# Attention stage of a three-part decoder layer: projections, normalisations and V placed at other score rounds, filler matmuls cut

## The diff under test

The tables move steps. The inner layer (PE steps 8 to 12 of "middle"), the normalisations (VectorE steps 13 to 15, and 8 and 9 of "first"), the turn of its result (PE 16) and the K and Q projections (18 to 22) come some rounds or part of a round earlier. V of the second attention, with its copy on VectorE, leaves "middle" and stands at rounds 3, 4 and 6 of that attention itself. The low part of the second maxima (VectorE "own" 1) goes from 11.5 to 8.8, its transfer (SP "own" 1) from 11 to 9. `FILL_START` goes from 7 fills a pair of batches to none, `FILL_FIRST` from 16 to 7.

```diff
--- before.py
+++ after.py
@@ -557,29 +557,30 @@
 
 
 FIRST, MIDDLE, LAST, TAIL = 16, 27, 10, 4
+V_STEP = 5
 ROUNDS = (H // 4) * T
 SWAP = ROUNDS
 END = 2 * ROUNDS
 AT_PE = {
-    "own": {0: 5.25, 1: 9.75, 2: 12.85, 3: 14.1, 4: 16.2},
+    "own": {0: 5.25, 1: 9.75, 2: 12.85, 3: 14.1, 4: 16.6, 5: 3.5, 6: 4.5},
     "tail": {0: 0, 2: 0},
-    "middle": {0: 0, 2: 0.5, 3: 0.75, 6: 1.5, 8: 4.75, 9: 6.25, 11: 8.75, 12: 9.75, 16: 16.7, 18: 16.7, 19: 16.95, 21: 16.95, 22: 16.95, 24: 16.95, 25: 16.95},
-    "last": {0: 0, 2: 0.25, 3: 2.25, 6: 7.25, 8: 14.7},
-    "first": {0: 2.5, 2: 3, 3: 4.25, 4: 5.75, 5: 6, 6: 8.25, 7: 10.75, 10: 15.45, 12: 16.95, 13: 16.95},
+    "middle": {0: 0, 2: 0.5, 3: 0.75, 6: 1.5, 8: 2.5, 9: 3.25, 11: 5.5, 12: 6.5, 16: 14.5, 18: 16.2, 19: 16.3, 21: 16.4, 22: 16.5},
+    "last": {0: 0, 2: 0.25, 3: 2.25, 6: 7.25, 8: 12.7},
+    "first": {0: 2.5, 2: 3, 3: 4.25, 4: 5.75, 5: 6, 6: 6.75, 7: 7.5, 10: 14.5, 12: 15.5, 13: 16.1},
 }
 AT_ACT = {
     "own": {0: 5.75, 1: 8.5},
     "tail": {},
-    "middle": {1: 0, 7: 2, 10: 7.25, 17: 14.95, 20: 16.45, 23: 16.95},
+    "middle": {1: 0, 7: 2, 10: 4.25, 17: 14.5, 20: 16.2, 23: 16.4},
     "last": {1: 0, 7: 7.5},
-    "first": {1: 1, 3: 4.75, 5: 6.25, 11: 15.45, 14: 16.95},
+    "first": {1: 1, 3: 4.75, 5: 6.25, 11: 14.5, 14: 16.1},
 }
 AT_DVE = {
-    "own": {0: 5, 1: 11.5, 2: 15.45, 3: 15.7, 4: 16.95},
+    "own": {0: 5, 1: 8.8, 2: 10, 3: 13, 4: 16.9, 5: 6.5},
     "tail": {1: 0, 3: 0},
-    "middle": {4: 0, 5: 0.25, 13: 12.2, 14: 14.45, 15: 16.2, 20: 16.7, 23: 16.95, 26: 16.95},
-    "last": {4: 1.75, 5: 4.75, 9: 16.7},
-    "first": {3: 5.75, 8: 11.5, 9: 12.25, 14: 16.95},
+    "middle": {4: 0, 5: 0.25, 13: 8.5, 14: 9, 15: 11, 20: 16.2, 23: 16.4},
+    "last": {4: 1.75, 5: 4.75, 9: 12.8},
+    "first": {3: 5.75, 8: 8.5, 9: 9.5, 14: 16.1},
 }
 AT_POOL = {
     "own": {},
@@ -589,7 +590,7 @@
     "first": {0: 4.75, 8: 8.7, 9: 16.95},
 }
 AT_SP = {
-    "own": {0: 1.5, 1: 11},
+    "own": {0: 1.5, 1: 9},
     "tail": {},
     "middle": {4: 0, 20: 11.7, 23: 13.95, 26: 16.45},
     "last": {5: 8.95},
@@ -597,8 +598,8 @@
 }
 
 FILL_TAIL = ((3, 2), (2, 3))
-FILL_START = ((1, 3), (0, 3))
-FILL_FIRST = ((5, 3), (3, 5))
+FILL_START = ((0, 0), (0, 0))
+FILL_FIRST = ((5, 1), (1, 0))
 FILL_SECOND = {1: 1, 2: 1, 3: 3}
 
 
@@ -1026,6 +1027,13 @@
             def own(i, l, a, n):
                 if n < HALVES:
                     turn_maxima(i, l, a, n)
+                elif n >= V_STEP:
+                    if a == 1:
+                        pe.wait_ge(k_lo[l].s, k_lo[l].at(i, 1))
+                        t = n - V_STEP
+                        last = by_token(l, th, W_VB, pD[l], t)
+                        if t == T - 1:
+                            last.then_inc(mm_v[l].s, 1)
                 else:
                     values(i, l, a, n - HALVES)
 
@@ -1138,12 +1146,6 @@
                     by_feature(l, W_QB, pT[l], 0, False)
                 elif n == 22:
                     by_feature(l, W_QB, pT[l], 1, False).then_inc(mm_q[l].s, 1)
-                elif n == 24:
-
-                    pe.wait_ge(k_lo[l].s, k_lo[l].at(i, 1))
-                    by_token(l, th, W_VB, pD[l], 0)
-                elif n == 25:
-                    by_token(l, th, W_VB, pD[l], 1).then_inc(mm_v[l].s, 1)
 
             def last(i, l, n):
                 if n == 0:
@@ -1370,6 +1372,13 @@
             def own(i, l, a, n):
                 if n < HALVES:
                     maxima_lo(i, l, a, n)
+                elif n == V_STEP:
+                    if a == 1:
+                        dve.wait_ge(mm_v[l].s, mm_v[l].at(i, 1))
+                        dve.tensor_tensor(va[l][:, :, :, 0:HD],
+                                          pD[l][:, :].rearrange("p (t h d) -> p t h d", t=T, h=H),
+                                          rows[:, R_BV, :].rearrange("p (h d) -> p h d", h=H).unsqueeze(1
+                                              ).to_broadcast([P, T, H, HD]), AD).then_inc(va_b[l].s, 1)
                 else:
                     context(i, l, a, n - HALVES)
 
@@ -1440,12 +1449,6 @@
                     heads_lo(i, l, 1, pD, k_hi, 1, k_lo0, k_lo)
                 elif n == 23:
                     heads_lo(i, l, 0, pT, q_hi, 1, q_lo0, q_lo)
-                elif n == 26:
-                    dve.wait_ge(mm_v[l].s, mm_v[l].at(i, 1))
-                    dve.tensor_tensor(va[l][:, :, :, 0:HD],
-                                      pD[l][:, :].rearrange("p (t h d) -> p t h d", t=T, h=H),
-                                      rows[:, R_BV, :].rearrange("p (h d) -> p h d", h=H).unsqueeze(1
-                                          ).to_broadcast([P, T, H, HD]), AD).then_inc(va_b[l].s, 1)
 
             def last(i, l, n):
                 if n == 4:
```

## What the kernel has to compute

```python
def _L0_xattn_ref(...):            # first attention, K and V from ctx + pos, Q from x + pos
    qh = (q @ Wq.T)...; kh = (k @ Wk.T)...; vh = (v @ Wv.T)...
    attn = softmax(qh kh^T / sqrt(HD)); attn_out = (attn vh) @ Wo.T
    x = _layer_norm(attn_out + q, ln1_g, ln1_b)
    ff = relu(x @ W1.T + b1) @ W2.T + b2          # the inner layer
    return _layer_norm(ff + x, ln2_g, ln2_b)

def _mha(x, wi, bi, wo, bo):       # second attention, Q, K, V from x
    q, k, v = split(x @ wi.T + bi)
    return softmax(q k^T / sqrt(hd)) v @ wo.T + bo

x = _layernorm(x + _L0_attn_ref(x, ...))
x = _layernorm(x + _L0_xattn_ref(ctx, ctx, x, ...))
attn_out = _mha(x, ...); x = _layernorm(x + attn_out); moe_out = _hier_moe(x, ...)
```

## The kernel as it stood

| | before |
|---|---|
| median of 3 runs | 824.83 us (824.42 to 829.65) |
| profiled execution: its own time, its span | 824.36 us, 822.5 us |
| granted TensorE clock, mean | 0.942 |
| TensorE busy | 690.9 us (84%) |
| VectorE busy | 481.8 us (59%) |
| ScalarE busy | 282.8 us (34%) |
| attention stage 390 to 470 us: TensorE, VectorE, ScalarE busy of 80 us | 75.37, 45.56, 26.29 us |
| the same stretch, granted clock | 1.00 |
| waits of TensorE 150 to 630 us: for exponentials, maxima | 7.3 us (15 times), 4.5 us (9 times) |

### Profiler output for the unedited kernel

The page is one execution under the profiler, slowest core; times in us unless marked ns, Lnnn a source line. Parts: engine busy times, 40 slices in busy tenths (PEclk is TensorE's granted clock), DMA queues, the critical chain, the costliest instruction groups (busy, mean ns, idle before and its releaser), DMA issues. The chain is left out here.

```text
span 822.5 us, 13385 instructions
## 1 busy us (share of the span) xinstructions
PE 690.9 (84%) x4702; PEld 492.1 (60%) x4702; DVE 481.8 (59%) x1261; ACT 282.8 (34%) x467; POOL 183.3 (22%) x205
## 2 busy tenths in 40 slices
PE   5862469998999999899998999999899797699990
PEld 4750356565666656566665656666565555598870
DVE  2996335738366473846738465563846634577774
ACT  2110114233242423325243241524324041476661
POOL 0000531111220111122011220201211000467754
PEclk9995659999999999999999999999999978799996
DMA  2390842251522325042240605233040503622200
GB/s 90 103 322 11 290 69 60 60 95 36 90 53 52 72 48 109 23 90 53 53 98 22 129 2 90 54 66 65 2 90 2 91 15 128 214 64 93 95 25 10
DMA packets 56775, 64.50 MB, mean 78 GB/s; under 512 B 7390, under 2 KB 50115, under 8 KB 56456
## 3 DMA queue, kind: packets, MB, share of 16 engines
q1 hardware_dynamic: 43256, 44.92, 22.8%
q10 hardware_dynamic: 10512, 10.62, 5.8%
q0 software_dynamic: 2944, 8.13, 3.1%
HBM read 29.56 MB, written 9.31 MB: 47 GB/s over the span
## 5 line engine op out<-in xcount | busy, mean ns | idle before, releaser
L1362 DVE TENSOR_REDUCE a_nmax<-wide 128x4 f32<-128x1024 f32 x128 | 150.4, 1213 | 42.6 <-PE wide L982 41.9
L856 POOL TENSOR_TENSOR a_rstd<-a_var,nhalf 128x2 f32<-128x2 f32 x40 | 27.9, 696 | 468.4 <-DVE a_var L1327 468.4
L1213 ACT ACTIVATE a_E<-wide 128x1024 f32<-128x1024 f32 x128 | 124.4, 1019 | 22.8 <-PE wide L982 22.3
L1186 ACT ACTIVATE a_th<-bank 128x512 f32<-128x512 f32 x48 | 28.6, 597 | 197.8 <-PE bank L921 197.8
L133 PE MATMUL bank<-a_th,dw 128*128 128x256 f32 x320 | 86.7, 408 | 3.7 <-ACT a_th L1186 3.5
L133 PE MATMUL bank<-dw,a_th 128*128 128x256 f32 x320 | 82.2, 388 | 0.0
L982 PE MATMUL wide<-a_K,a_Q 48*128 48x256 f32 x512 | 63.9, 333 | 18.1 <-DVE a_nmax L1362 8.5
L133 PEld LDWEIGHTS bank<-a_th,dw 128*128 128x128 f32 x320 | 58.4, 196 | 22.9 <-ACT a_th L1186 9.7
L133 PEld LDWEIGHTS bank<-dw,a_th 128*128 128x128 f32 x320 | 57.2, 190 | 22.0 <-ACT a_th L1186 10.5
L982 PE MATMUL wide<-a_Q,a_K 50*128 50x256 f32 x512 | 61.0, 328 | 11.1 <-ACT a_E L1213 7.7
L971 PE MATMUL bank<-a_E,a_va 128*32 128x256 f32 x1024 | 69.4, 389 | 0.9 <-ACT a_E L1213 0.9
(11 more groups left out here) (274 smaller groups left out, 1146.5 us busy)
## 6 DMA issues: line engine op xcount, KB each, us to landing
a_K<-a_stage SPq DMA_DIRECT2D x64, 128.0 KB, 3.6
a_Q<-a_stage SPq DMA_DIRECT2D x64, 128.0 KB, 4.7
w<-in_w_dram SPq DMA_DIRECT2D x1, 4096.0 KB
a_K<-a_stage ACTq DMA_DIRECT2D x32, 128.0 KB, 3.0
a_Q<-a_stage ACTq DMA_DIRECT2D x32, 128.0 KB, 4.4
xc_d<-a_x SPq DMA_DIRECT2D x16, 256.0 KB, 4.2
m_w<-in_w_dram SPq DMA_DIRECT2D x8, 512.0 KB, 7.3
dw<-in_wall_dram SPq DMA_DIRECT2D x9, 256.0 KB, 4.6
```

Source lines behind the costliest of these rows:

```text
L856: pool.tensor_tensor(rstd[l][:, :], var[l][:, :], nhalf[:, 0:T], ALU.pow).then_inc(rs_ok[l].s, 1)
L1186: act.activation(halves(dst[l]), pT[l][:, :], ACT.Copy).then_inc(done[l].s, 1)
L1213: act.activation(Ex[g % 2][:, kt, :, :], pW[r % 2][:, :].rearrange("p (h s) -> p h s", h=4), ACT.Exp, scale=HD ** -0.5).then_inc(ex.s, 1)
L1362: dve.tensor_reduce(nmax[l][:, t, :].rearrange("p (h c q e) -> p h q c e", h=HALVES, c=C, q=2)[:, jj // 2, jj % 2, :, :], pW[r % 2][:, :]. ...
```

## Forecast, written ahead of the run

The prediction took TensorE, partly busy with padding, to set the pace in the attention stage. Gains of 7 + 5 + 4 us less 4 us made 12 us, so 813 us, 8 times in 10 between 799 and 826.

## On the chip

Change in run time: +5.6%.

The changed kernel takes 872.39 us (median of 6 runs, 866.86 to 878.8) against 825.03 us before: a ratio of 1.0558, 95% interval 1.0519 to 1.0597. It is slower by 47 us.

A forecast was written before the change was run, and what follows sets the result against it.

The forecast's parts named there:

- TensorE has slack in the first rounds, which V and the inner layer fill: First score rounds: TensorE has room while VectorE takes maxima, so moved work fits in place of fills there.
- VectorE's maxima back to back: First score rounds: four maxima in 4.76 us on VectorE, read as showing slack on TensorE.
- idle time that better filled rounds recover: Attention stage: 4 us gained out of 4.5 us idle on maxima and 7.3 us on exponentials.
- Q and K land earlier still, since V no longer follows them: Before an attention's first scores: Q and K already arrive without a wait, so the start fills can go.
- 28 fills ahead of the first scores count in full, 7 us: Right before first scores: removing these fills gains their full time except in the last pair, 7 us.
- half of the 36 in the first rounds, 5 us: First score rounds: of 36 fills removed there, half count as gain, 5 us.
- The low part of the second maxima, 4 us: VectorE, behind statistics and centring: up to 1 us later, 0.3 us reaching TensorE in each of 14 attentions, 4 us lost.
- 0.58 us of idle time at 449.78 us: TensorE before scores: read as their wait for the transfer of the low part of the second maxima.
- The adverse case: Attention stage: transfer costs 16 us, VectorE bounds first rounds, only 7 us return, about 834 us; slower by over 1%: 0.13.

## Looking back

### Why the prediction was wrong

The forecast was 813 us, between 799 and 826; measured were 872.39 us.

**Main cause.** Moving the inner layer, the normalisations and the projections up costs the time, together with the smaller moves that go with them (none of these was measured by itself). With every move of the change but V's, and with all fills as before, the kernel took 880.5 us, ratio 1.064 (1.0576 to 1.0705). It executes as many TensorE instructions as the kernel before, and of the 55.6 us that its span grew, 33.8 us are longer busy time of TensorE and 21.8 us stand outside it. In the change itself, whose span grew by 43.8 us, about 35 us are slower instructions and 26.3 us stand outside busy time, less the 18 us of the fills that are gone. It comes about in three steps.

1. *The moved products stand in front of the scores.* TensorE works through its instructions in their order, and in the first eight rounds a maximum takes VectorE 1.22 us. With a fill, a product's half and V's half between them, two scores now started 2.59 us apart. VectorE's idle time ahead of its maxima rose from 42.6 to 79.7 us, and its last maxima ended 15.82 us after an attention's first scores, before 13.06. This isn't the clock's doing: with idle places filled so that the clock was 0.99, it was still 76.2 us and 15.34 us. No run moved the products apart to win it back.
2. *TensorE runs dry at the turn from maxima to exponentials.* The work that stood there had moved up: waits of 1.32, 0.54 and 0.64 us in a row, and its waits for maxima from 150 to 650 us rose from 7.5 to 23.7 us.
3. *Its clock falls.* Behind these waits the granted clock is at the lower of its two levels, 1.2 of 2.4 GHz, and a product of 1.07 us takes 1.93 us. The mean clock from 150 to 650 us fell from 1.00 to 0.92. Matmuls without use, put only at the turn, made the changed kernel 14 us faster (858.13 us); put in all idle places they gave back 22.5 us of 47 (849.85 us). That is a net gain, with the fills' own time in it, and the 25 us that stayed aren't divided between waits and fills. The Trainium skill, "TensorE: Matmul & The Clock Gate", section "HAM oscillation — how this bites in real kernels", puts the cold penalty at the throttled time times one half. An estimate by that rule: a mean of 0.92 over 500 us is 80 us at the lower level, so 40 us. The trace stays below it: the kernel with every move but V's had the same mean of 0.92, and its TensorE was busy 33.8 us longer over the whole span.

**Step by step.**

- *TensorE has slack in the first rounds, which V and the inner layer fill: the step that failed.* The prediction took VectorE's maxima back to back as a sign of room on TensorE. But TensorE was nearly full there too (between 436 and 444 us 7.43 of 8 us, VectorE 7.67); the two engines were balanced. 5 us of gain were counted for the fills there and 4 us for idle time that better filled rounds recover. Instead TensorE spent 26.3 us more outside its busy time than before.
- *It never asked what the moved work left behind, and put the clock at nothing.* Before, a half of the inner layer's second product stood on each side of the first exponentials' scores and covered VectorE's last maxima. Moved to rounds 5 and 6, it left the turn bare, and the clock, at 1.00 in the stretch that was read, fell for 79 us between 150 and 650 us.
- *Q and K land earlier still, since V no longer follows them: this doesn't help.* What counts is the time from the end of Q's product to the first scores. Before it was 10.0 us (459.5 to 469.5), and Q was there; with V's 2 us of matmuls and three fills gone from it, TensorE was ready sooner and waited until 9.9 us (524.7 to 534.6) had passed. Waits for Q rose from 2.5 to 11.7 us. With V moved alone they were 12.8 us, and the kernel took 836.89 us, ratio 1.0113 (1.0066 to 1.016), at full clock.
- *28 fills ahead of the first scores count in full, 7 us, and half of the 36 in the first rounds, 5 us.* One start was looked at, where the scores followed the fills at once; a start whose fills hide a wait looks the same. With the fill cuts alone, on the kernel before, the mean clock fell to 0.93 over the stage, and the kernel took 844.4 us, ratio 1.0192 (1.0146 to 1.0237): 18 us of padding removed, 18 us lost. One of its seven falls of the clock came behind a wait of 1.56 us for Q at a start; the other six came in the first score rounds. So fills that filled no long wait had held the clock. In the moved kernel the same cut did no harm that shows: 872.39 us without those fills (866.86 to 878.8), 883.67 us with them (871.56 to 885.56).
- *The low part of the second maxima, 4 us.* The prediction took 0.58 us of idle time at 449.78 us as a wait of the scores for its transfer. That row is a weight load; the matmul of these scores had begun within 0.1 us of the end of the one before. In the changed kernel the low part did come later behind its transposition (1.9 us, before 0.8), but the waits for its transfer went from 1.9 us to none between 150 and 650 us; exponentials were waited for first. With fills at the turn they came back, at 3.0 us. The term isn't seen in the change.
- *The adverse case*, first rounds bound by VectorE and a late transfer, 834 us, named VectorE for what was TensorE's order, and left out the clock.

### What to carry to other kernels

Before moving work up in an in-order stream, read the stream at both ends: what the work will stand in front of (here scores that another engine needs every 1.2 us) and which wait it covers where it stands now. Two engines that are both full in a phase have no slack to give. Padding matmuls are judged by the wait that shows up without them and by the granted clock, not by their own duration.

### What the hardware showed

The granted clock fell on modest idle time. In the kernel before, with single waits of at most 0.9 us from 150 to 650 us and TensorE busy 464.24 of 500 us, it stayed at 1.00. In the changed kernel, with TensorE busy 442.23 of 500 us, it fell twelve times, for 79 us in all: nine times at the turn from maxima to exponentials or within 8 us behind it, where waits of 0.5 to 1.3 us stand close together, and three times behind a wait of 1.7 to 2.3 us for Q. With V moved alone (457.04 us busy) it did not fall, although such waits of 1.4 to 2.4 us for Q stood in each second attention. With only the fills cut (459.88 us busy) it fell seven times, for 68 us in all, mostly behind waits of less than 0.8 us in the first score rounds. So neither the length of a single wait nor the busy time of the whole stretch tells when it falls, and what does stays open here. More matmuls, none of them needed, made the changed kernel faster by 14 us (only at the turn) and by 22.5 us (in all idle places).
